# Building a routing table on Trainium2: eight token tiles of marks at once in bfloat16, on VectorE alone

## The chip, the cores and the metric

The kernel runs on one core of one Trainium2 chip. Its engines work side by side, each through its own queue of instructions, and meet only at semaphores: TensorE (matmuls, and weight loads as instructions of their own), VectorE, ScalarE, GpSimd, and SyncE, which only issues transfers here. The metric is the device time of one execution in microseconds; several runs are made, and their median is compared.

## What is computed

One decoder layer over 16 sequences of 256 tokens with 512 features, in float32: a state-space block, a long convolution as cross mixing, and a mixture of experts. The change lies at the start of the last:

```
probs = softmax(logits);  biased = probs + e_score_correction_bias
_, idx = top_k(biased, 2)                       # 12 choices: 8 experts, 4 that pass x through
rw = take_along_axis(probs, idx) * 1.5
w_full = sum(one_hot(idx, 12) * rw[..., None], axis=-2)
act = silu(x @ gate_w[e]) * (x @ up_w[e]);  expert_out[e] = act @ down_w[e]
out = sum_e w_full[e] * expert_out[e] + x * sum(w_full[8:])
```

## The kernel before

The program is a row of stages, `mamba`, `long_conv`, `route`, `experts`, each a block of instructions for every engine. A block ends for all engines together: the next one starts when each has come to its end.

`route` turns the choice of experts into a table. The 4096 tokens are 32 tiles of 128 (`NG`), each with two picks (`TOPK`), so 64 columns q of 128 tokens. The slots of the experts are `TILES` = 72 tiles of 128 places, and each expert's tokens fill whole tiles. For each token and pick VectorE works out its place within a tile (`place_p`) and its tile (`place_t`) from ranks and counts; `ends` is the running sum of the tiles of each expert. Between these stand two by-products for the next stage: `tile_expert`, the expert of each of the 72 tiles (L1670 to L1673, on one partition), and `more`, the number of tile pairs (L1675 to L1677). Nearly every VectorE operation there waits for the one before it (the helper `then`).

Then the table: for each q, `is_place` (128 tokens x 128 places, 1 where the token's place is) and `is_tile` (128 tokens x 72 tiles, the token's number where its tile is) are made from a row of numbers, and TensorE multiplies them into the accumulator `table`, which ends up holding the token number at [place, tile]. All of it is float32, and a float32 matmul of this kernel is two passes. VectorE makes the marks of two columns (L1706, L1707), GpSimd those of every third (L1565, L1566). Four buffers (`DEEP`) hold marks; the maker of column q waits until the matmul of column q - 4 is done. At the end VectorE reads `table` and writes `tokens`, with a dummy row for empty slots (L1711 to L1713).

Meanwhile SyncE issues its transfers in a fixed order: 16 loads of `gate_up` weights, 512 KB each (L1529, L1530), the store of the routing weights (L1533), and 32 stores of x, scaled by ScalarE (L1575), into the output (L1536). Only after the last issue does it come to the end of its block. In `experts`, GpSimd gathers the rows of each tile by `tokens` and adds the results into the output; its first add waits until the stores of x have landed.

Of the kernel before, what the change touches and what calls it, by code (L numbers as in the profile page):

```python
# [15 lines left out]
P = 128  # L16
# [39 lines left out]
def wait_for(eng, sem, value):  # L56

    if isinstance(value, int) and value <= 0:
        return
    eng.wait_ge(sem, value)  # L60


def hold(eng, sem, value, held):

    if isinstance(value, int) and value <= 0:
        return
    eng.wait_ge(sem, value)  # L67
    eng.sem_inc(held, 1)  # L68
# [1391 lines left out]
def route(nc, io, x2, pre, rt):  # L1460


    with ExitStack() as ctx:
        sb = lambda name, shape, dt=F32: ctx.enter_context(nc.sbuf_tensor(name, shape, dt))
        sem = lambda name: ctx.enter_context(nc.semaphore(name))
        DEEP = 4
        before = sb("before", [P, P])
# [19 lines left out]
        counti = sb("counti", [P, NR], I32)  # L1487
        ends = sb("ends", [P, NR])
        zeros = sb("zeros_r", [P, DM])
# [3 lines left out]
        token = sb("token_r", [P, TOPK, NG])  # L1493
        number = sb("number_r", [P, P])
        is_place = sb("is_place", [P, DEEP, P])
        is_tile = sb("is_tile", [P, DEEP, TILES])
        tilee = sb("tilee", [1, TILES])
        pp = ctx.enter_context(nc.psum_tensor("prefix", [P, 512], F32))
# [8 lines left out]
        step = sem("r_step")  # L1507
        marked_place, marked_pool, table_mm = sem("marked_place"), sem("marked_pool"), sem("table_mm")
        cleared = sem("cleared_r")
        weighed, w_stored = sem("weighed"), sem("w_stored")  # L1510

        ZERO_SHARE, PLACED = 24, 69

        def on_gpsimd(q):
            return q % 3 == 2

# [26 lines left out]
        def _(pool):  # L1543
# [6 lines left out]
                           allow_small_or_imprecise_dtypes=True).then_inc(const_set, 1)  # L1550
            nc.gpsimd.iota(token[:], [[0, TOPK], [P, NG]], base=1, channel_multiplier=1,
                           allow_small_or_imprecise_dtypes=True).then_inc(const_set, 1)
            nc.gpsimd.iota(number[:], [[1, P]], base=0, channel_multiplier=0,
                           allow_small_or_imprecise_dtypes=True).then_inc(const_set, 1)
            pool.wait_ge(const_set, 7)
# [3 lines left out]
            flat_token = token[:].rearrange("p k h -> p (k h)")  # L1559
            hold(pool, step, PLACED, pool_held)  # L1560
            for q in range(TOPK * NG):
                if not on_gpsimd(q):
                    continue
                wait_for(pool, table_mm, q - DEEP + 1)
                nc.gpsimd.tensor_scalar(is_place[:, q % DEEP, :], number[:], place_p[:, q:q + 1], None, ALU.is_equal).then_inc(marked_pool, 1)  # L1565
                nc.gpsimd.tensor_scalar(is_tile[:, q % DEEP, :], number[:, 0:TILES], place_t[:, q:q + 1], flat_token[:, q:q + 1],  # L1566
                                        ALU.is_equal, ALU.mult).then_inc(marked_pool, 1)

# [9 lines left out]
        @block.tensor  # L1578
        def _(pe):
            pe.wait_ge(const_set, 8)  # L1580

            pe.wait_ge(marks_ready, 1)
            flat = marked[:].rearrange("p h e -> p (h e)")
            nc.tensor.matmul(pp[:, 0:NG * NR], before[:], flat, start=True, stop=True)
            nc.tensor.matmul(pc[:, 0:NG * NR], ones[:], flat, start=True, stop=True).then_inc(counted, 1)


            for q in range(TOPK * NG):
                if on_gpsimd(q):
                    pe.wait_ge(marked_pool, 2 * (q // 3 + 1))  # L1590
                else:
                    pe.wait_ge(marked_place, 2 * (q - q // 3 + 1))
                nc.tensor.matmul(table[:, 0:TILES], is_place[:, q % DEEP, :], is_tile[:, q % DEEP, :], start=q == 0,
                                 stop=q == TOPK * NG - 1).then_inc(table_mm, 1)

        @block.vector
        def _(dve):
# [18 lines left out]
            dve.wait_ge(const_loaded, 16)  # L1616
            dve.wait_ge(const_set, 8)
            b = bias[:]
            then(nc.vector.tensor_tensor(biased[:], probs[:], over(b, 0, [list(b.ap[0]), [0, NG], [1, NE]]), ALU.add))
            for k in range(TOPK):  # L1620

# [44 lines left out]
            then(nc.vector.tensor_copy(count[:], counti[:]))  # L1666
            then(nc.vector.tensor_tensor_scan(ends[:], count[:], zeros[:, 0:NR], 0.0, ALU.add, ALU.add))

            tileno = number[0:1, 0:TILES]
            then(nc.vector.tensor_scalar(tilee[:], tileno, ends[0:1, 0:1], None, ALU.is_ge))  # L1670
            for e in range(1, NR - 1):
                then(nc.vector.scalar_tensor_tensor(tilee[:], tileno, ends[0:1, e:e + 1], tilee[:], ALU.is_ge, ALU.add))
            then(nc.vector.tensor_copy(rt["tile_expert"][:], tilee[:]))  # L1673

            then(nc.vector.tensor_scalar(rt["more"][:], ends[0:1, NR - 1:NR], 1.0, None, ALU.add))  # L1675
            then(nc.vector.tensor_scalar(rt["more"][:], rt["more"][:], 1, None, ALU.arith_shift_right))
            then(nc.vector.tensor_scalar(rt["more"][:], rt["more"][:], 2, -1, ALU.max, ALU.add))  # L1677
            then(nc.vector.tensor_tensor(ends[:], ends[:], count[:], ALU.subtract))

# [4 lines left out]
            then(nc.vector.tensor_copy(rank_flat, ranki[:, 0, :]))  # L1684
            n = ends[:]
            then(nc.vector.tensor_tensor(rank_t[:], ranki[:, 1, :].rearrange("p (h e) -> p h e", e=NR),
# [11 lines left out]

            flat_token = token[:].rearrange("p k h -> p (k h)")

            assert done == PLACED, done
            for q in range(TOPK * NG):
                if on_gpsimd(q):
                    continue
                wait_for(dve, table_mm, q - DEEP + 1)
                nc.vector.tensor_scalar(is_place[:, q % DEEP, :], number[:], place_p[:, q:q + 1], None, ALU.is_equal).then_inc(marked_place, 1)  # L1706
                nc.vector.tensor_scalar(is_tile[:, q % DEEP, :], number[:, 0:TILES], place_t[:, q:q + 1], flat_token[:, q:q + 1],  # L1707
                                        ALU.is_equal, ALU.mult).then_inc(marked_place, 1)
# [273 lines left out]
```

## Time and profile before

| | us |
|---|---|
| median of three runs | 1800.82 (1800.57 to 1803.28) |
| the profiled execution | 1802.44 |
| its span, first to last instruction | 1800.7 |
| `route`, from 1458.5 to 1520.5 of the span | 62 |
| of it the marks, 1487.6 to 1519.4 | 31.9 |
| `experts`, from 1520.5 to the end | 280 |

All other times below are of the profiled execution, in us from the start of its span. TensorE has two clock levels, 1.2 and 2.4 GHz; the profile gives the granted clock as a share of the higher.

### The profile page before, as it was taken

Reading aid. Unit: us, or ns where it says so; the run is one execution under the profiler, and the core shown is the slowest. Engines: PE = TensorE matmul, PEld = TensorE weight load, DVE = VectorE, ACT = ScalarE, POOL = GpSimd, SP = SyncE. Lnnn points to the kernel's source line nnn. Section 1 sums busy time; section 2 is a strip of 40 time slices with the busy share of each in tenths; the row PEclk is TensorE's granted clock in tenths of the full one; section 3 lists DMA queues with packets and bytes.
Section 4 is the critical chain, followed back from the end, with each engine's and each line's share of the span. In section 5 each row is a group of like instructions: output and inputs, shape, how many; then the busy total and the mean of one; then the engine's idle time right before and its main releaser. Section 6 shows DMA issues by size and latency. Waiting matters only on the chain. (4 is left out here: it accounts for less than half of the span.)

```text
span 1800.7 us, 30384 instructions
## 1 busy us (share of the span) xinstructions
PE 1552.2 (86%) x8720; PEld 1132.3 (63%) x8721; DVE 1187.2 (66%) x2321; ACT 898.2 (50%) x2052; POOL 941.7 (52%) x1101
## 2 busy tenths in 40 slices
PE   4699999999999989999973889999998837999994
PEld 3678878787878878877852455566565536434441
DVE  5587877887778977789834898889886665000000
ACT  3575766666666767667643434444433342322221
POOL 0144444544445434444453787878776406566653
PEclk9799999999999999999996999999998855999997
DMA  5222122222122221222217111222242166344442
GB/s 177 82 85 91 57 93 97 96 90 91 59 105 92 99 93 55 95 96 96 79 41 241 51 48 44 66 72 62 78 118 84 65 208 218 69 77 76 79 74 47
DMA packets 104505, 164.01 MB, mean 91 GB/s; under 512 B 30208, under 2 KB 56832, under 8 KB 104128
## 3 DMA queue, kind: packets, MB, share of 16 engines
q1 hardware_dynamic: 86224, 126.39, 21.6%
q0 software_dynamic: 9376, 19.55, 6.2%
q10 hardware_dynamic: 8784, 16.78, 2.5%
q8 instruction: 36, 0.59, 0.1%
q14 instruction: 85, 0.70, 0.1%
HBM read 125.91 MB, written 35.74 MB: 90 GB/s over the span
## 5 line engine op out<-in xcount | busy, mean ns | idle before, releaser
L1415 PE MATMUL conv_whole<-kv,toep 128*128 128x512 f32 x640 | 357.3, 641 | 24.0 <-DVE prods L1301 24.0
L820 PE MATMUL ring<-xn_hi,win_hi 128*128 128x256 f32 x1088 | 326.4, 300 | 5.1 <-DVE xn_lo L606 2.6
L820 PE MATMUL ring<-xn_lo,win_hi 128*128 128x256 f32 x1088 | 312.6, 287 | 0.0
L820 PE MATMUL ring<-xn_hi,win_lo 128*128 128x256 f32 x1088 | 311.7, 287 | 0.0
L377 POOL TENSOR_TENSOR yz<-ysum,zs 128x256 f32<-128x256 f32 x128 | 120.2, 939 | 311.9 <-DVE ysum L713 311.9
L619 DVE SCALAR_TENSOR_TENSOR xc<-xraw,convw,xc 128x256 f32<-128x256 f32 x384 | 239.1, 687 | 0.0
L1417 PEld LDWEIGHTS conv_half<-kv,toep 128*128 128x128 f32 x640 | 126.0, 197 | 161.9 <-issue 161.9
L820 PEld LDWEIGHTS ring<-xn_hi,win_hi 128*128 128x128 f32 x1088 | 212.1, 195 | 21.4 <-issue 12.0
L820 PEld LDWEIGHTS ring<-xn_lo,win_hi 128*128 128x128 f32 x1088 | 212.8, 196 | 0.8
L820 PEld LDWEIGHTS ring<-xn_hi,win_lo 128*128 128x128 f32 x1088 | 211.8, 195 | 0.0
L487 ACT ACTIVATE mix<-mix,cum_neg 128x256 f32<-128x256 f32 (+1 forms) x512 | 183.9, 442 | 5.6 <-POOL mix L398 5.3
L381 POOL TENSOR_TENSOR yz_lo<-yz,yz_hi 128x256 fp32r<-128x256 f32 x128 | 105.3, 822 | 153.3 <-ACT sq L500 153.3
L1858 DVE TENSOR_TENSOR act_e<-sg,gate_up_p 128x256 f32<-128x256 f32 x36 | 15.2, 421 | 235.0 <-ACT sg L1833 235.0
L1318 DVE TENSOR_REDUCE ot<-prods 128x128 f32<-128x1408 f32 x64 | 167.0, 2610 | 2.0
L1880 PE MATMUL gate_up_p<-gate_up,xgt 128*128 x288 | 139.8, 609 | 13.1 <-issue 13.1
L499 ACT CAST yz_hi<-yz 128x256 fp32r<-128x256 f32 x128 | 51.6, 403 | 185.7 <-POOL yz L377 184.3
L705 DVE TENSOR_TENSOR mix<-mix,gmask 128x768 f32<-128x768 f32 x128 | 136.3, 1076 | 11.7 <-ACT mix L487 10.9
L398 POOL TENSOR_SCALAR_AFFINE_SELECT mix<-mix 128x512 f32<-128x512 f32 x128 | 87.3, 705 | 64.7 <-DMA mix<-sums 64.7
L1130 POOL TENSOR_TENSOR kv<-ke 128x1536 f32<-128x1536 f32 x32 | 110.5, 3453 | 14.7 <-DMA ke<-in_ctx 13.7
L1415 PEld LDWEIGHTS conv_whole<-kv,toep 128*128 128x128 f32 x640 | 101.0, 199 | 25.7 <-DVE prods L1301 25.7
L1140 POOL TENSOR_TENSOR prods<-prods 128x384 f32<-128x384 f32 x64 | 64.0, 1001 | 97.7 <-DVE prods L1311 97.6
L872 PE MATMUL res<-wout_hi,yz_hi 128*128 128x512 f32 x256 | 108.2, 423 | 7.5 <-DVE xr L677 3.9
(253 smaller groups left out, 3363.7 us busy)
## 6 DMA issues: line engine op xcount, KB each, us to landing
mix<-sums SPq DMA_DIRECT2D x64, 768.0 KB, 4.4
xt<-in_x SPq DMA_DIRECT2D x16, 512.0 KB, 3.6
xr<-in_x SPq DMA_DIRECT2D x16, 512.0 KB, 3.8
x<-xr SPq DMA_DIRECT2D x16, 512.0 KB, 2.8
ke<-in_ctx SPq DMA_DIRECT2D x32, 256.0 KB, 4.0
toep<-padded SPq DMA_DIRECT2D x32, 256.0 KB, 3.8
xn<-xn_b ACTq DMA_DIRECT2D x32, 256.0 KB, 2.0
out<-x SPq DMA_DIRECT2D x32, 256.0 KB, 3.5
```

The costliest lines, as they stand in the source:

```text
L377: nc.gpsimd.tensor_tensor(yz[:, k % 2, :], ysum[:, k % 2, :], zs[:, k, :], ALU.mult).then_inc(yz_ready, 1)
L381: nc.gpsimd.tensor_tensor(yz_lo[:, k % 2, :], yz[:, k % 2, :], yz_hi[:, k % 2, :].bitcast(F32), ALU.subtract).then_inc(ylo_ready, 1)
L487: last = nc.scalar.activation(mix[:, h, a:b], mix[:, h, a:b], ACT.Exp, bias=cum_neg[:, t * NH + h:t * NH + h + 1])
L619: nc.vector.scalar_tensor_tensor(tile(c, u), xraw[:, c, tap:tap + SEQ], convw[:, c, tap:tap + 1], tile(c, u), ALU.mult, ALU.add).then_inc( ...
L705: nc.vector.tensor_tensor(pair, pair, over(g0, 0, [list(g0.ap[0]), [0, 2], [1, SCAN]]), ALU.mult).then_inc(mixed_by, 1)
L820: mm = nc.tensor.matmul(out, l[a], r[b], start=i == 0, stop=i == len(pairs) - 1)
L872: mm = nc.tensor.matmul(res[t][:], y[:, t * P:(t + 1) * P], w, start=k == 0 and i == 0, stop=k == KI - 1 and i == 2)
L1130: nc.gpsimd.tensor_tensor(kv[:, u, :, GB:WB].rearrange("p m (s g) -> p m s g", g=GB), rows, moved, ALU.mult).then_inc(kv_ready, 1)
L1318: nc.vector.tensor_reduce(ot[:, u, lb, :], over(r0, 0, [part_r, [1, GB], [GB, RSUM]]), AX.X, ALU.add).then_inc(sum_dve, 1)
L1415: nc.tensor.matmul(yw[lb][:], toep[:, u, (lb - mb) * P:(lb - mb + 1) * P], kv[:, u, mb, 0:WB], start=mb == 0, stop=mb == lb)
L1417: mm = nc.tensor.matmul(yh[lb % 2][:, 0:HB], toep[:, u, (lb - mb) * P:(lb - mb + 1) * P], kv[:, u, mb, WB:SB], start=mb == 0, stop=mb == lb)
L1880: mm = nc.tensor.matmul(pg[u][:], xgt[:, u, k, :], rt["gate_up"][:, e, k, :], start=k == 0, stop=k == KD - 1)
```

## The change

Eight columns q are marked at once, in eight batches, with two buffers of a batch. Numbers, places and tiles are cast to bfloat16 first. One VectorE operation makes `is_tile` of eight columns (128 x 576), one `is_place` (128 x 1024); both compare a row of numbers, read eight times over, with eight keys, each read along a whole row. A token number does not fit bfloat16, so it is split in two parts that do: `height` (the token tile, 0 to 31) and `within` (1 to 128). Two further operations multiply `is_tile` by each and put them side by side in `worth`, so the matmul has 144 columns, not 72, in bfloat16. The reader puts both halves together again. GpSimd makes no marks; it now works out the expert numbers by seven comparisons and six additions on one partition, and `more` and the cast to `tile_expert` go behind the marks. A copy `starts` takes the place of overwriting `ends`.

```diff
-        DEEP = 4
+        AT_ONCE, DEEP = 8, 2
...
+        is_place = sb("is_place", [P, DEEP, AT_ONCE, P], BF16)
+        is_tile = sb("is_tile", [P, DEEP, AT_ONCE, TILES], BF16)
+        worth = sb("worth", [P, DEEP, AT_ONCE, 2, TILES], BF16)
...
+            tileno = number[0:1, 0:TILES]
+            total, one = tilee[:, 0, :], tilee[:, 1, :]
+            pool.wait_ge(ends_ready, 1)
+            nc.gpsimd.tensor_scalar(total, tileno, ends[0:1, 0:1], None, ALU.is_ge).then_inc(tile_step, 1)
+            for e in range(1, NR - 1):
+                nc.gpsimd.tensor_scalar(one, tileno, ends[0:1, e:e + 1], None, ALU.is_ge).then_inc(tile_step, 1)
+                pool.wait_ge(tile_step, 2 * e)
+                nc.gpsimd.tensor_tensor(total, total, one, ALU.add).then_inc(tile_step, 1)
+                pool.wait_ge(tile_step, 2 * e + 1)
...
             for q in range(TOPK * NG):
-                if on_gpsimd(q):
-                    pe.wait_ge(marked_pool, 2 * (q // 3 + 1))
-                else:
-                    pe.wait_ge(marked_place, 2 * (q - q // 3 + 1))
-                nc.tensor.matmul(table[:, 0:TILES], is_place[:, q % DEEP, :], is_tile[:, q % DEEP, :], start=q == 0,
-                                 stop=q == TOPK * NG - 1).then_inc(table_mm, 1)
+                g, u, i = q // AT_ONCE, q // AT_ONCE % DEEP, q % AT_ONCE
+                if i == 0:
+                    pe.wait_ge(marked_at, MARKS * (g + 1))
+                nc.tensor.matmul(table[:, 0:2 * TILES], is_place[:, u, i, :], worth[:, u, i, :, :].rearrange("p w t -> p (w t)"),
+                                 start=q == 0, stop=q == TOPK * NG - 1).then_inc(table_mm, 1)
...
+            then(nc.vector.tensor_copy(number_b[:], number[:]))
+            then(nc.vector.tensor_copy(height_b[:], height[:].rearrange("p k h -> p (k h)")))
...
+            then(nc.vector.tensor_copy(place_b[:], place_p[:]))
+            then(nc.vector.tensor_copy(tile_b[:], place_t[:]))
+
+            def against(numbers, keys, g, n):
+
+                a, b = numbers[:, 0:n], keys[:, g * AT_ONCE:(g + 1) * AT_ONCE]
+                return over(a, 0, [list(a.ap[0]), [0, AT_ONCE], [1, n]]), over(b, 0, [list(b.ap[0]), [1, AT_ONCE], [0, n]])
+
+            for g in range(BATCHES):
+                u = g % DEEP
+                wait_for(dve, table_mm, AT_ONCE * (g - DEEP + 1))
+                nc.vector.tensor_tensor(is_tile[:, u, :, :], *against(number_b[:], tile_b[:], g, TILES), ALU.is_equal).then_inc(marked_at, 1)
+                nc.vector.tensor_tensor(is_place[:, u, :, :], *against(number_b[:], place_b[:], g, P), ALU.is_equal).then_inc(marked_at, 1)
+                dve.wait_ge(marked_at, MARKS * g + 1)
+                _, high = against(number_b[:], height_b[:], g, TILES)
+                nc.vector.tensor_tensor(worth[:, u, :, 0, :], is_tile[:, u, :, :], high, ALU.mult).then_inc(marked_at, 1)
+                nc.vector.tensor_scalar(worth[:, u, :, 1, :], is_tile[:, u, :, :], within[:, 0:1], None, ALU.mult).then_inc(marked_at, 1)
...
             dve.wait_ge(table_mm, TOPK * NG)
-            then(nc.vector.tensor_scalar(empty[:], table[:, 0:TILES], 0.0, dummy[:, 0:1], ALU.is_equal, ALU.mult))
-            then(nc.vector.scalar_tensor_tensor(rt["tokens"][:, 0:TILES], table[:, 0:TILES], -1.0, empty[:], ALU.add, ALU.add))
+            then(nc.vector.tensor_copy(low_part[:], table[:, TILES:2 * TILES]))
+            then(nc.vector.scalar_tensor_tensor(found[:], table[:, 0:TILES], float(P), low_part[:], ALU.mult, ALU.add))
+            then(nc.vector.tensor_scalar(empty[:], found[:], 0.0, dummy[:, 0:1], ALU.is_equal, ALU.mult))
+            then(nc.vector.scalar_tensor_tensor(rt["tokens"][:, 0:TILES], found[:], -1.0, empty[:], ALU.add, ALU.add))
```

VectorE behind the counts of each expert, before: `ends` is the running sum, `tilee` the expert numbers on one partition.

```order
L1667 SCALAR_TENSOR_TENSOR ends<-count,zeros_r 128x8
L1670 TENSOR_SCALAR tilee<-number_r,ends 1x72
L1672 SCALAR_TENSOR_TENSOR tilee<-number_r,ends,tilee 1x72 x6
L1673 CAST tile_expert<-tilee 1x72
L1675 TENSOR_SCALAR more<-ends 1x1
L1676 TENSOR_SCALAR more<-more 1x1
L1677 TENSOR_SCALAR more<-more 1x1
L1678 TENSOR_TENSOR ends<-ends,count 128x8
L1681 CAST ranki<-rank 128x256
```

The same place now:

```order
L1680 SCALAR_TENSOR_TENSOR ends<-count,zeros_r 128x8
L1682 TENSOR_TENSOR starts<-ends,count 128x8
L1685 CAST ranki<-rank 128x256
L1686 TENSOR_SCALAR ranki<-ranki 128x256
L1687 TENSOR_SCALAR ranki<-ranki 128x256
```

The expert numbers went to GpSimd, the pair count behind the marks.

VectorE at the step from the places to the marks, before; the last two rows follow each other 43 times.

```order
L1694 TENSOR_REDUCE place_t<-work 128x32
L1695 TENSOR_REDUCE col_r<-pick 128x32
L1696 SCALAR_TENSOR_TENSOR place_t<-col_r,place_t 128x32
L1706 TENSOR_SCALAR is_place<-number_r,place_p 128x128
L1707 TENSOR_SCALAR is_tile<-number_r,place_t,token_r 128x72
```

The same place now; the last four rows stand eight times.

```order
L1700 SCALAR_TENSOR_TENSOR place_t<-col_r,place_t 128x32
L1703 CAST place_b<-place_p 128x64
L1704 CAST tile_b<-place_t 128x64
L1714 TENSOR_TENSOR is_tile<-number_b,tile_b 128x576
L1715 TENSOR_TENSOR is_place<-number_b,place_b 128x1024
L1718 TENSOR_TENSOR worth<-is_tile,height_b 128x8x72
L1719 TENSOR_SCALAR worth<-is_tile,within_r 128x8x72
```

86 marking operations with one tensor input became 32 longer ones, 24 of them with two.

GpSimd behind its constants, before; the last two rows stand 21 times.

```order
L1551 IOTA token_r 128x64
L1553 IOTA number_r 128x128
L1556 AFFINE_SELECT before<-before 128x128
L1565 TENSOR_SCALAR is_place<-number_r,place_p 128x128
L1566 TENSOR_SCALAR is_tile<-number_r,place_t,token_r 128x72
```

The same place now; the last two rows stand six times.

```order
L1561 IOTA height_r 128x64
L1563 IOTA within_r 128x1
L1565 IOTA number_r 128x128
L1568 AFFINE_SELECT before<-before 128x128
L1574 TENSOR_SCALAR tilee<-number_r,ends 1x72
L1576 TENSOR_SCALAR tilee<-number_r,ends 1x72
L1578 TENSOR_TENSOR tilee<-tilee 1x72
```

GpSimd's marks are gone, and it starts on `ends`, not on the places.

## Rows read from the trace of the kernel before

**Rows 1.** Busy time by stretch: length, each engine's busy us (count), clock, DMA, GB/s.

```profile
1487.50:1519.50 32.00, 30.35 (x128) 28.14 (x128) 20.94 (x88) 7.72 (x11) 25.24 (x42) 0.50 0.81 267
...
1530.00:1533.00 3.00, 3.00 (x6) 1.17 (x5) 0.00 (x0) 1.54 (x2) 1.68 (x3) 0.63 0.32 89
```

**Rows 2.** Timeline, one round: start, us, engine, line, output<-inputs, [idle before <-releaser].

```profile
1508.24 2.64 PEld L1593 LDWEIGHTS table<-is_tile,is_place 128*128 128x128 f32 x12 [0.28 <-POOL is_tile L1566]
...
1508.84 0.61 POOL L1566 TENSOR_SCALAR is_tile<-number_r,place_t,token_r 128x72 f32<-128x72 f32 x1
1508.98 0.33 DVE L1706 TENSOR_SCALAR is_place<-number_r,place_p 128x128 f32<-128x128 f32 x1 [0.69 <-PE table L1593]
1509.24 0.30 DVE L1707 TENSOR_SCALAR is_tile<-number_r,place_t,token_r 128x72 f32<-128x72 f32 x1
1509.46 0.27 DVE L1706 TENSOR_SCALAR is_place<-number_r,place_p 128x128 f32<-128x128 f32 x1
...
1511.16 2.64 PEld L1593 LDWEIGHTS table<-is_tile,is_place 128*128 128x128 f32 x12 [0.28 <-POOL is_tile L1566]
```

**Rows 3.** Timeline, the end of the stage and the start of the next.

```profile
1517.60 0.61 POOL L1566 TENSOR_SCALAR is_tile<-number_r,place_t,token_r 128x72 f32<-128x72 f32 x1
...
1518.00 0.31 DVE L1707 TENSOR_SCALAR is_tile<-number_r,place_t,token_r 128x72 f32<-128x72 f32 x1
1519.44 0.29 DVE L1711 TENSOR_SCALAR empty_slot<-table,dummy_row 128x72 f32<-128x72 f32 x1 [1.14 <-PE table L1593]
...
1520.03 0.23 DVE L1713 TENSOR_SCALAR tokens<-zeros_r,dummy_row 128x2 int32<-128x2 f32 x1
1520.53 0.21 POOL L1754 MEMSET ident_e<- 128x128 f32 x1 [2.32 <-POOLq L1463]
...
1522.88 1.23 POOL L1765 DMA_INDIRECT xg<-xn,idcur  x1 [0.95 <-POOL idcur L1762]
```

**Rows 4.** Timeline of SyncE's queue, its 32 stores of x merged.

```profile
1482.83 27.26 SPq L1536 DMA_DIRECT2D out<-x  x32
```

**Rows 5.** SyncE at the stage's end: its wait (total, times, longest), and its arrival.

```profile
SPq L1463 <- PEq L1463: 10.1, 1, 10.1
...
L1463 SPq COMPARE_BRANCH  x1: 38/38/38, 1510.2 to 1510.2; - x1
```

**Rows 6.** Busy time by stretch, for the transfers: the last two columns.

```profile
1461.00:1512.00 51.00, 25.15 (x102) 22.68 (x103) 39.29 (x139) 22.66 (x32) 20.07 (x34) 0.50 1.06 342
...
1513.00:1516.00 3.00, 2.92 (x14) 2.72 (x14) 1.93 (x8) 0.00 (x0) 2.48 (x5) 0.50 0.00 0
```

**Rows 7.** Timeline of GpSimd, ahead of its first scattered add.

```profile
1541.29 0.18 POOL L1781 COPY idout<-tokens 128x1 int32<-128x1 int32 x1 [3.82 <-ACT yt L1822]
```

**Rows 8.** Timeline of VectorE from the running sum to the first mark.

```profile
1477.93 0.25 DVE L1670 TENSOR_SCALAR tilee<-number_r,ends 1x72 f32<-1x72 f32 x1
1478.21 1.87 DVE L1672 SCALAR_TENSOR_TENSOR tilee<-number_r,ends,tilee 1x72 f32<-1x72 f32 x6
...
1480.11 0.18 DVE L1673 CAST tile_expert<-tilee 1x72 int32<-1x72 f32 x1
...
1480.86 0.17 DVE L1678 TENSOR_TENSOR ends<-ends,count 128x8 f32<-128x8 f32 x1
...
1487.57 0.29 DVE L1706 TENSOR_SCALAR is_place<-number_r,place_p 128x128 f32<-128x128 f32 x1
```

**Rows 9.** VectorE's groups by shape, 1455 to 1525: busy us, mean ns, idle.

```profile
L1623 DVE TENSOR_TENSOR work<-biased,col_r 128x384 f32<-128x384 f32 x2 | 1.1, 558 | 0.1
...
L1693 DVE TENSOR_TENSOR work<-pick,rank_t 128x256 f32<-128x256 f32 x2 | 0.8, 425 | 0.1
...
L1661 DVE TENSOR_TENSOR rank<-prefix,carry 128x256 f32<-128x256 f32 x1 | 0.6, 594 | 0.0
...
L1684 DVE CAST rank<-ranki 128x256 f32<-128x256 int32 x1 | 0.3, 293 | 0.0
...
L1645 DVE TENSOR_SCALAR var_r<-var_r 128x32 f32<-128x32 f32 x1 | 0.2, 180 | 0.0
```

More of the change, by code:

```diff
@@ L1488, in route @@
         ends = sb("ends", [P, NR])
+        starts = sb("starts", [P, NR])
         zeros = sb("zeros_r", [P, DM])
@@ L1492, in route @@
         place_t = sb("place_t", [P, TOPK * NG])
-        token = sb("token_r", [P, TOPK, NG])
+        height = sb("height_r", [P, TOPK, NG])
+        within = sb("within_r", [P, 1])
         number = sb("number_r", [P, P])
-        is_place = sb("is_place", [P, DEEP, P])
-        is_tile = sb("is_tile", [P, DEEP, TILES])
-        tilee = sb("tilee", [1, TILES])
+        number_b = sb("number_b", [P, P], BF16)
+        height_b = sb("height_b", [P, TOPK * NG], BF16)
+        place_b = sb("place_b", [P, TOPK * NG], BF16)
+        tile_b = sb("tile_b", [P, TOPK * NG], BF16)
+        is_place = sb("is_place", [P, DEEP, AT_ONCE, P], BF16)
+        is_tile = sb("is_tile", [P, DEEP, AT_ONCE, TILES], BF16)
+        worth = sb("worth", [P, DEEP, AT_ONCE, 2, TILES], BF16)
+        low_part = sb("low_part", [P, TILES])
+        found = sb("found", [P, TILES])
+        tilee = sb("tilee", [1, 2, TILES])
         pp = ctx.enter_context(nc.psum_tensor("prefix", [P, 512], F32))
@@ L1550, in _ @@
                            allow_small_or_imprecise_dtypes=True).then_inc(const_set, 1)
-            nc.gpsimd.iota(token[:], [[0, TOPK], [P, NG]], base=1, channel_multiplier=1,
+            nc.gpsimd.iota(height[:], [[0, TOPK], [1, NG]], base=0, channel_multiplier=0,
+                           allow_small_or_imprecise_dtypes=True).then_inc(const_set, 1)
+            nc.gpsimd.iota(within[:], [[0, 1]], base=1, channel_multiplier=1,
                            allow_small_or_imprecise_dtypes=True).then_inc(const_set, 1)
@@ L1554, in _ @@
                            allow_small_or_imprecise_dtypes=True).then_inc(const_set, 1)
-            pool.wait_ge(const_set, 7)
+            pool.wait_ge(const_set, 8)
             nc.gpsimd.affine_select(out=before[:], in_=before[:], compare_op=ALU.is_gt, fill=0.0, base=0,
                                     pattern=[[1, P]], channel_multiplier=-1).then_inc(const_set, 1)
[L1559 to L1567, printed above, removed]
+            tileno = number[0:1, 0:TILES]
[7 more added lines that the diff above has]
+                pool.wait_ge(tile_step, 2 * e + 1)
         @block.scalar
@@ L1579, in _ @@
         def _(pe):
-            pe.wait_ge(const_set, 8)
+            pe.wait_ge(const_set, 9)
             pe.wait_ge(marks_ready, 1)
@@ L1666, in _ @@
             then(nc.vector.tensor_copy(count[:], counti[:]))
[L1667 to L1678, printed above, removed]
+            nc.vector.tensor_tensor_scan(ends[:], count[:], zeros[:, 0:NR], 0.0, ALU.add, ALU.add).then_inc(ends_ready, 1)
+            dve.wait_ge(ends_ready, 1)
+            then(nc.vector.tensor_tensor(starts[:], ends[:], count[:], ALU.subtract))
             rank_flat = rank[:].rearrange("p h e -> p (h e)")
@@ L1684, in _ @@
             then(nc.vector.tensor_copy(rank_flat, ranki[:, 0, :]))
-            n = ends[:]
+            n = starts[:]
             then(nc.vector.tensor_tensor(rank_t[:], ranki[:, 1, :].rearrange("p (h e) -> p h e", e=NR),
@@ L1696, in _ @@
                 then(nc.vector.scalar_tensor_tensor(at_t, col[:], float(TILES), at_t, ALU.mult, ALU.add))
[L1699 to L1708, printed above, removed]
+            then(nc.vector.tensor_copy(place_b[:], place_p[:]))
@@ L1710, in _ @@
+            then(nc.vector.tensor_scalar(rt["more"][:], ends[0:1, NR - 1:NR], 1.0, None, ALU.add))
+            then(nc.vector.tensor_scalar(rt["more"][:], rt["more"][:], 1, None, ALU.arith_shift_right))
+            then(nc.vector.tensor_scalar(rt["more"][:], rt["more"][:], 2, -1, ALU.max, ALU.add))
+            dve.wait_ge(tile_step, TILE_STEPS)
+            then(nc.vector.tensor_copy(rt["tile_expert"][:], tilee[:, 0, :]))
             dve.wait_ge(table_mm, TOPK * NG)
-            then(nc.vector.tensor_scalar(empty[:], table[:, 0:TILES], 0.0, dummy[:, 0:1], ALU.is_equal, ALU.mult))
```

12 lines of the change are left out of this document (7 added, 5 removed).

## The prediction

> **What bounds the kernel now.** I read the stretch of the routing table first, then who is late at its end, then the single operations. The table of stretches shows that from 1487.5 to 1519.5 us nothing but marks runs, beside ScalarE's scaling of x, which ends first: VectorE is busy 20.9 of 32 us, GpSimd 25.2, TensorE 30.4, and TensorE's granted clock is 0.50, its lower level of 1.2 GHz [rows 1]. The timeline of one round of six token tiles repeats every 2.92 us (1508.24 to 1511.16). In it TensorE's weight loads, two for each tile since the data are float32, run 2.64 us for 12, that is 0.22 us a pass, and then wait 0.28 us for GpSimd's last mark; VectorE in its turn waits 0.69 us for TensorE [rows 2]. So TensorE bounds the round, with a buffer ring of four that lets it run dry once per round, and 64 tiles take 64/6 x 2.92 = 31.1 us. The last mark ends at 1518.31, the table is read at 1519.44, and VectorE is done at 1520.03 + 0.23 = 1520.26; GpSimd begins the next stage at 1520.53 and its first gather at 1522.88 [rows 3].
>
> Next to this chain runs another: SyncE. It has to issue 32 stores of x to the output before it may leave the stage. Its issues take from 1482.83 to 1510.09 [rows 4]. It then waits 10.1 us at the end of the stage, where it has arrived at 1510.2 [rows 5]. Those issues go at the pace of the transfers: from 1461 to 1512 the DMA engines are busy throughout and move 342 GB/s, and from 1513 nothing moves [rows 6]. **So what the change can win is capped at 10.1 us**, however fast marks become. No later work is tied to a fixed moment: the first scattered add, which needs the stores landed, comes at 1541.29 and waits for ScalarE [rows 7]. Whatever the stage ends earlier, the expert stage begins earlier.
>
> **The change part by part**, on VectorE's own time line, from the start of the first mark, 1487.57 before [rows 8].
>
> 1. Two casts more ahead of the choice of experts. One-input rows give 0.180 us for 32 columns and 0.293 for 256 [rows 9], thus 0.50 ns a column: 0.23 us for 128 and 0.20 for 64, with 0.04 us between dependent operations, 0.50 us together. They delay everything behind them by that, TensorE's two prefix matmuls and ScalarE's scaling of x too; the stores of x do not feel it, since they are paced by the transfers.
> 2. Expert numbers and pair count leave the chain: 1477.93 to 1480.86 [rows 8], minus 2.93 us. The subtraction that stood behind them stays.
> 3. Two casts of 64 columns ahead of the marks: 0.47 us with their gaps.
> 4. GpSimd now works on the expert numbers, in 13 operations, while VectorE prepares the places. Its mark of 72 columns took 0.61 us [rows 2]; 13 of these are 8 us at most, from about 1478.5 to 1487, and VectorE asks for the result after its last mark some 20 us later. So the wait costs nothing; if that cover were gone, up to 8 us. What the trace does not show is VectorE's slowing beside GpSimd in that stretch. Its mark of 128 columns took 0.27 to 0.33 us beside GpSimd [rows 2], so 0 to 0.06 us for some 20 operations, 0 to 1.2 us in all, nothing below zero as before GpSimd was idle there. I take 0.30, as only part of them meets one.
>    The first mark therefore starts at 1487.57 + 0.50 - 2.93 + 0.47 + 0.30 = 1485.91.
> 5. Marks: eight rounds of four operations in bfloat16. No row shows a 2-byte operation. The rows with two inputs take 0.558 us for 384 columns and 0.425 for 256, so 0.156 fixed plus 1.04 ns a column, and the first of these reads one value again and again along its inner columns, as the keys of the marks do [rows 9]. The trace holds a rate of half that per column only where one tensor is read. So for two inputs the ends are 0.5 and 1.04 ns (above that see the rival that ends slower), and I take 1.04, the value of the rows of the same form: 576 columns 0.76 us, 1024 columns 1.22. The one-input product by the token's place, 576 columns: at the one-input rate of float32 0.50 us, at the two-input rate 0.80, and below not under its fixed 0.20. I take 0.35, half the slope of the one-input row, as an element is half as large. Neighbours that do not wait start 0.07 to 0.08 us before the other has ended (0.30 us long, 0.22 apart [rows 2]), so I subtract 0.08 from each: 0.68 + 1.15 + 0.68 + 0.27 = 2.78 us a round, 8 rounds 22.2 us. The new wait for is_tile has is_place ahead of it, and the wait for TensorE concerns the round before last, so both are met. Last mark: 1485.91 + 22.24 + 0.08 = 1508.23.
>    The Trainium skill has a rule here that speaks against what bfloat16 might promise (Vector Engine (DVE) Microarchitecture Reference, 5.1 Performance modes): a two-input operation doubles its rate only if every operand is 2-byte with an inner step of one, and one element read 16 times over ran at single rate. By it the two-input marks cost what I take; by the page's quadruple rate for a one-input operation the product would be 0.35 us. No run here shows either yet.
> 6. TensorE: one pass a tile, not two, 144 columns, not 72. The pass of 0.22 us [rows 2] is the nearest row; two of them (0.44) are the upper end and a pass at the full clock (0.11) the lower. Twice the columns at half the passes over 2-byte data, so I take 0.22: 1.76 us a round, beside VectorE's 2.78. Only the last round is on the path, 1.76 us, and 0.35 us to the reader: before, GpSimd's last mark ended at 1518.21, two tiles of 0.44 us follow it, to 1519.09, and the table was read at 1519.44 [rows 3]. Together 2.11. Beside it lie pair count and the expert cast, 0.75 us. Table ready to read: 1510.34.
> 7. Reading the table: three operations took 0.82 us [rows 3]; five, two of them from the matmul's banks, at 0.23 to 0.29 each with gaps: 1.33. VectorE is done at 1511.67, and SyncE has been there since 1510.2, so VectorE stays the last, by a little.
>
> Sum: 1520.26 - 1511.67 = **8.6 us less**. The profiled execution took 1802.44 us with a span of 1800.70, the median of the three runs is 1800.82; the sum is taken from the span and applied to the median: 1800.82 - 8.6 = **1792.2 us**. The 1.62 us between that execution and the median are left as they are.
>
> **Rivals.**
>
> *Two-input marks at 0.5 ns a column.* 0.38 + 0.61 + 0.38 + 0.27 = 1.64 us, less than TensorE's 1.76, so a round is about 1.8 and the table is read by 1503.6. Then SyncE is last and the cap holds: 10.1 us, 1790.7. For it: half-size elements. Against it: no two-input row under 1.04 ns.
>
> *No overlap and a slow product.* 0.76 + 1.23 + 0.76 + 0.80 + 0.08 = 3.63 us a round, 6.8 us more than in the sum: 1.8 us won, 1799.0. For it: strided output of the product. Against: the overlap stands in every round now.
>
> *TensorE bounds the rounds*, 0.44 us a tile: 3.52 a round, done near 1518.5, 1799.1. Against it: half the passes.
>
> *Slower than before: 2-byte columns at the price of the slowest row.* The addition with a strided input took 0.594 us for 256 columns [rows 9], 1.71 ns a column. If all four marks paid that, a round is 1.06 + 1.83 + 1.06 + 1.10 = 5.05 us, 18.2 us more than in the sum, 9.6 us slower than before: 1810.4. It decides from 3.85 us a round. Against it: the marks' inputs lie in a row or stand still.
>
> *The stage ends early and the end does not move.* The expert stage begins with TensorE at its lower level, and from 1530 to 1533 the mean is 0.63, so the rise falls there [rows 1]; if the clock rose later after the first gather than now, or gathers met the last stores (landed by 1513, the new first gather about 1514), some of it would come back. All of it: 1800.8. Against: nothing there waits for a fixed time. A few tenths of it are in the range.
>
> **How the numbers follow.** Forecast 0.60, double rate 0.20, slow marks 0.08, TensorE 0.04, end not moved 0.04, slower 0.04. A measurement of this kernel tells about 0.2%, 3.6 us, from no change, so faster means under 1797.2: forecast, double rate and part of the slow marks, 0.84; same 0.12; slower 0.04. The range goes from the cap with 1 us of scatter, 1789.7, to 1797.0, where four fifths and a little more lie; the forecast's own range is 1790.2 to 1794.5.
>
> **What would show it.** In the profile after: two-input marks of 0.76 and 1.23 us (or 0.46 and 0.69 for the first rival); rounds of 2.8 us; weight loads 0.22 us apart with TensorE idle between rounds at 0.50; the first mark near 1485.9; the end of VectorE near 1511.7 with SyncE's wait at the stage's end down from 10.1 to about 1.5 us (GpSimd or VectorE waiting for SyncE would be the first rival); the rest of the span shifted unchanged. It is wrong if rounds pass 3.5 us, if SyncE arrives elsewhere than 1510, or if the expert stage is longer than the 280 us it lasts now.

## The result, and the profile after

| us | before | after |
|---|---|---|
| median of 4 runs each | 1800.69 (1798.89 to 1803.28) | 1788.92 (1788.40 to 1791.65) |
| ratio, with its 95% interval | | 0.9937 (0.9919 to 0.9954) |
| the profiled execution | 1802.44 | 1791.65 |
| its span | 1800.7 | 1788.6 |
| `route` | 1458.5 to 1520.5: 62.0 | 1455.5 to 1508.1: 52.6 |
| `experts` | 280.2 | 280.5 |

The change is faster, by 11.8 us in these runs; 8.6 was forecast, and the median lies 0.8 us below the range's low end, 1789.7. In the two traces 9.4 us of the difference lie in `route`, the stage that was changed. Of the 12.1 us by which the spans differ, 3.0 lie ahead of it, in stages that the change does not touch; whether those belong to the change is the first question for the experiments.

The round of marks that answers to [rows 2], from the timeline of the profile after (start, us, engine, line, operation, output<-inputs, [idle before <-releaser]); it stands eight times. In these lines PE is TensorE's matmuls, PEld its weight loads, DVE VectorE, ACT ScalarE, POOL GpSimd and SP SyncE; the last line shows only the first three of the next eight loads, as the window ends there:

```profile
1483.17 0.76 DVE L1714 TENSOR_TENSOR is_tile<-number_b,tile_b 128x576 bf16<-128x576 bf16 x1
1483.85 1.22 DVE L1715 TENSOR_TENSOR is_place<-number_b,place_b 128x1024 bf16<-128x1024 bf16 x1
1484.98 0.75 DVE L1718 TENSOR_TENSOR worth<-is_tile,height_b 128x576 bf16<-128x576 bf16 x1
1485.65 0.36 DVE L1719 TENSOR_SCALAR worth<-is_tile,within_r 128x576 bf16<-128x576 bf16 x1
1485.93 0.75 DVE L1714 TENSOR_TENSOR is_tile<-number_b,tile_b 128x576 bf16<-128x576 bf16 x1
1486.07 0.85 PEld L1604 LDWEIGHTS table<-worth,is_place 128*128 128x128 bf16 x8 [15.06 <-DVE worth L1719]
...
1488.82 0.25 PEld L1604 LDWEIGHTS table<-worth,is_place 128*128 128x128 bf16 x3 [1.90 <-DVE worth L1719]
```

A round takes 1485.93 - 1483.17 = 2.76 us for eight columns, where it took 2.92 for six. Not one of VectorE's operations waits. TensorE's eight weight loads end after 0.85 us, and 1.90 us then pass without one until the next `worth`. So the bound has moved from TensorE to VectorE. The stretch of marks says the same, in the window that answers to [rows 1] (length, then busy us of PE, PEld, DVE, ACT, POOL, the granted clock, DMA share, GB/s):

```profile
1483.00:1506.00 23.00, 8.64 (x62) 6.61 (x63) 22.77 (x37) 9.78 (x14) 0.00 (x0) 0.50 1.06 342
```

VectorE is busy 22.77 of 23 us, and TensorE's granted clock stays at 0.50, its lower level. The end of the stage, which answers to [rows 3]:

```profile
1504.92 0.36 DVE L1719 TENSOR_SCALAR worth<-is_tile,within_r 128x576 bf16<-128x576 bf16 x1
...
1505.33 0.85 PEld L1604 LDWEIGHTS table<-worth,is_place 128*128 128x128 bf16 x8 [1.90 <-DVE worth L1719]
...
1505.72 0.18 DVE L1725 CAST tile_expert<-tilee 1x72 int32<-1x72 f32 x1
1506.59 0.23 DVE L1728 COPY low_part<-table 128x72 f32<-128x72 f32 x1 [0.69 <-PE table L1604]
...
1507.68 0.23 DVE L1732 TENSOR_SCALAR tokens<-zeros_r,dummy_row 128x2 int32<-128x2 f32 x1
1508.18 0.20 POOL L1773 MEMSET ident_e<- 128x128 f32 x1 [26.23 <-POOLq L1463]
...
1510.61 1.20 POOL L1784 DMA_INDIRECT xg<-xn,idcur  x1 [0.95 <-POOL idcur L1781]
```

From the end of the last mark, 1505.28, to the reading of the table there are 1.31 us, and VectorE is done at 1507.91. And SyncE at the stage's end, which answers to [rows 5]: its wait (total, times, longest), then its arrival (duration in ns, start).

```profile
SPq L1463 <- PEq L1463: 0.6, 1, 0.6
```

```profile
L1463 SPq COMPARE_BRANCH  x1: 38/38/38, 1507.4 to 1507.4; - x1
```

SyncE comes 51.9 us after the stage's start, as before (51.7), and its wait has gone from 10.1 us to 0.6. Hardly anything is left of it: the two chains now end together.

### The profile page after: what moved, and what is told of

It reads as the page before. It is cut to its first block and busy times, and to the rows that moved or that the text cites. A ratio compares the mean times of both kernels' runs of the same rounds, so it can differ in the third digit from the quotient of the medians.

```text
span 1788.6 us, 30175 instructions
## 1 busy us (share of the span) xinstructions
PE 1524.9 (85%) x8656; PEld 1106.7 (62%) x8657; DVE 1187.3 (66%) x2266; ACT 897.7 (50%) x2052; POOL 921.5 (52%) x1073
## 5 line engine op out<-in xcount | busy, mean ns | idle before, releaser
L499 ACT CAST yz_hi<-yz 128x256 fp32r<-128x256 f32 x128 | 51.6, 403 | 185.1 <-POOL yz L377 183.7
```

## The experiments

All are variants of the kernel after, except the runs of the kernel before itself. Runs that were timed together, on one chip, share their runs of the kernel before: 31 for the first two below, the float32 marks and the expert numbers, and 13, on a second chip, for the third profile, the unit steps and the late stores. The two single runs of the kernel before were on a third.

### Both kernels again: how much of the 11.8 us is the change

Two theories for the 3 us ahead of `route`: chance, or a layout of the program that shortens the earlier stages too. The kernel before, once more:

> The kernel before, unchanged, to see what two executions of the same program differ by. The question is the 2.9 us that the changed kernel was ahead when its routing stage began (1455.6 us after the start of its span, against 1458.5), in stages that the change does not touch. Theory A, scatter: the clock of TensorE falls to its lower level at other moments in each execution, so here too the routing stage begins elsewhere than 1458.5, by 1 us or more, and the stage itself lasts 62.0 us again. Theory B, the program: something in the new program makes the earlier stages faster, and this one begins at 1458.5 within 0.5 us. Time by both 1800.7, ratio 1.000.

The kernel after, once more:

> The changed kernel, unchanged. Theory A, scatter: its routing stage begins elsewhere than 1455.6 by 1 us or more and lasts 52.5 us again, 9.5 less than before, and with more runs the time comes to about 9.5 to 11 us under before. Theory B, the program: it begins at 1455.6 within 0.5 us, and the time is 12 us under before.

Measured: the kernel before against itself 1802.41 us over 12 runs, ratio 1.0002 (0.9986 to 1.0017), which is what a comparison gives where there is no difference. The kernel after 1790.99 over 12 runs (1786.59 to 1798.00), against 1800.04 over 31 (1795.68 to 1807.76): ratio 0.9955 (0.9937 to 0.9973), that is 8.1 us won, between 4.9 and 11.3. `route` took 62.0 us and 52.6, as in the first two traces, from 1458.4 and from 1454.0: in the kernel before the start stayed, as the second theory says, in the kernel after it moved by 1.5 us, as the first says. A third profile of the kernel after:

> The changed kernel once more, for the scatter of the stages ahead of the routing stage. So far the routing stage began at 1455.5 and 1454.0 in it, and at 1458.5 and 1458.4 in the kernel before. Scatter: it begins anywhere from 1453 to 1461 and lasts 52.5. Program: at 1455 within 1 us.

It took 1791.25 us over 4 runs, ratio 0.9958 (0.9928 to 0.9988), and its profiled execution only 1781.7. Its `route` has the usual 52.6 us, but starts at 1446.2, so the earlier stages were 9.3 us shorter than in the first profile of the same program. The four runs of this set, one program on one chip, have spans from 1779.7 to 1796.3 us. The chance theory then asks for the same in the kernel before:

> The kernel before, unchanged, once more, for where its routing stage starts. Theory (scatter ahead of the stage): the start moves by several us between executions of one program, here too, as it did after the change (1446.2 to 1455.5), while the stage keeps its 62.0 us. Rival (the change shortens the earlier stages through the program's layout): before starts at 1458.4 to 1458.5 each time, as in its two profiles so far.

> As the run ahead of it: theory, a start several us away from 1458.5 in at least one of the two, stage 62.0; rival, 1458.5 within 0.5 again.

Here it missed: `route` starts at 1457.8 and 1457.6, each within 1 us of 1458.5, and again lasts 62.0 us (single runs of 1801.66 and 1801.80 us; a third run beside them, not traced, took 1797.19). Four profiles of the kernel before agree within 0.9 us on that start; those of the kernel after have 1455.5, 1454.0 and 1446.2. The five variants below, which change nothing ahead of `route`, start it between 1453.3 and 1460.5 us, two of them later than any profile of the kernel before. From the profiles alone a shift by the program's layout is not excluded. The timed runs speak against it. The spans of the 12 runs of the kernel after have a mean of 1790.0 us, those of the 43 runs of the kernel before on the same chip 1799.6: 9.6 us. `route` gives 9.4 and `experts` takes some 0.8 back (280.5, 281.5 and 280.9 us in three profiles, against 280.0 to 280.5 in four), so about 1.0 is left for the earlier stages, while the difference of these two means is itself uncertain by a standard error of 1.4 us (standard deviations of 4.4 and 3.2). And the scatter is in the kernel before too, between runs that were timed and not traced: 12 us from the fastest to the slowest of 31. It goes with TensorE's clock: of the 43, the 11 with a mean granted clock of 0.933 or less have a mean span of 1803.1 us, the 14 with 0.936 or more 1797.0. So by these estimates the change itself is worth 8 to 10 us, where the interval of the timed runs alone allows 4.9 to 11.3, and two to four of the first 11.8 were the luck of four runs. One thing stays open: between span and time lie 1.7 to 1.8 us in every run of the kernel before, but about 3 to 3.8 in 5 of the 12 of the kernel after, outside what a trace shows.

### Float32 marks: what the halves of the change are worth

Here everything stays, eight columns at once and no GpSimd marks, but the marks are float32.

```diff
-        number_b = sb("number_b", [P, P], BF16)
+        number_b = sb("number_b", [P, P])
...
-        is_place = sb("is_place", [P, DEEP, AT_ONCE, P], BF16)
+        is_place = sb("is_place", [P, DEEP, AT_ONCE, P])
...
-        worth = sb("worth", [P, DEEP, AT_ONCE, 2, TILES], BF16)
+        worth = sb("worth", [P, DEEP, AT_ONCE, 2, TILES])
```

> The changed kernel with its number, key and mark tiles in float32; nothing else differs. It tells what bfloat16 itself gives. Theory: nothing on VectorE's two-input marks, which stay at 0.76 and 1.22 us, 0.14 us on the product by the token's place (0.50, not 0.36), but all of TensorE's share: a tile is two passes of 0.22 to 0.24 us again, 3.5 to 3.8 us a round, so TensorE bounds the rounds, and the stage lasts 27.6 + 2.9 + 8 rounds of 3.5 to 3.8 + 1.9 = 60.5 to 63 us; time about 8 to 10.5 us over the changed kernel. Rival: half-size elements are what made the marks short; then the two-input marks are longer than 0.76 and 1.22 us here.

1796.76 us over 10 runs, ratio 0.9973 (0.9956 to 0.9990); `route` from 1457.6 to 1513.9, 56.3 us, where 60.5 to 63 were expected; the time lies 5.8 us over the 1790.99 of the kernel after, where 8 to 10.5 were expected. VectorE's part came as expected: from the timeline of that run, the first round, the third (where VectorE waits for TensorE) and the fourth.

```profile
1485.23 0.76 DVE L1714 TENSOR_TENSOR is_tile<-number_b,tile_b 128x576 f32<-128x576 f32 x1
1485.90 1.22 DVE L1715 TENSOR_TENSOR is_place<-number_b,place_b 128x1024 f32<-128x1024 f32 x1
...
1487.70 0.52 DVE L1719 TENSOR_SCALAR worth<-is_tile,within_r 128x576 f32<-128x576 f32 x1
...
1488.27 6.13 PEld L1604 LDWEIGHTS table<-worth,is_place 128*128 128x128 f32 x32 [15.20 <-DVE worth L1719]
...
1492.52 0.76 DVE L1714 TENSOR_TENSOR is_tile<-number_b,tile_b 128x576 f32<-128x576 f32 x1 [1.40 <-PE table L1604]
...
1495.57 2.01 PEld L1604 LDWEIGHTS table<-worth,is_place 128*128 128x128 f32 x16 [1.16 <-DVE worth L1719]
```

The two-input marks cost 0.76 and 1.22 us in float32 as in bfloat16, so bfloat16 wins nothing on them; on the product it wins 0.52 - 0.36 = 0.16 us a round. TensorE was late only once, by 1.40 us, because its clock did not stay where the theory had left it. The windows of that run, same columns as above:

```profile
1487.00:1490.00 3.00, 1.73 (x7) 1.73 (x8) 3.00 (x6) 3.00 (x6) 0.00 (x0) 0.50 1.19 112
1490.00:1493.00 3.00, 3.00 (x16) 3.00 (x15) 1.60 (x4) 3.00 (x5) 0.00 (x0) 0.55 1.04 400
1493.00:1496.00 3.00, 2.05 (x17) 1.84 (x16) 3.00 (x5) 1.85 (x3) 0.00 (x0) 1.00 1.05 404
1496.00:1499.00 3.00, 2.33 (x19) 2.11 (x18) 3.00 (x6) 0.00 (x0) 0.00 (x0) 1.00 1.05 395
```

TensorE ran without a gap in the second window, and at its end the granted clock rises from 0.50, its lower level, to 1.00, the higher. From then on sixteen passes take 2.01 us and TensorE waits for VectorE. So float32 loses 3.7 us to bfloat16 in this stage (56.3 against 52.6): 1.40 for the one wait, 1.1 for eight rounds of 2.90 in place of 2.76, and 1.1 at the end, where 2.38 us pass between the last mark and the reading of the table (1510.03 to 1512.41) and not 1.31. Had the clock stayed at 0.50, a pass would have gone on at 1.73 / 8 = 0.22 us, as in [rows 2], and a round of sixteen would have been 3.5 us, TensorE's: that is the case that had been expected. As the clock went here, 5.7 of the 9.4 us come from fewer and longer marks and from what left the chain, not from the type; of these 5.7 the next variant finds 1.7 for the expert numbers, and the rest was not taken apart.

### Expert numbers back on VectorE

The seven comparisons and six additions go back ahead of the places, as in the kernel before; nothing else moves.

```diff
+            tileno, total = number[0:1, 0:TILES], tilee[:, 0, :]
+            then(nc.vector.tensor_scalar(total, tileno, ends[0:1, 0:1], None, ALU.is_ge))
+            for e in range(1, NR - 1):
+                then(nc.vector.scalar_tensor_tensor(total, tileno, ends[0:1, e:e + 1], total, ALU.is_ge, ALU.add))
```

> The changed kernel with the expert numbers worked out on VectorE as before (one comparison and six fused steps, 2.35 us with the gaps) ahead of the places; GpSimd does nothing there. Theory: 2.35 us come back, but VectorE's preparation of the places, which in the changed kernel took 7.0 us beside GpSimd from the first cast of ranks to the last place, takes 6.5 again, so VectorE ends 1.8 us later and the stage lasts 54.3 us; the time rises by 1.8. Rival, no hindrance between the two engines: the preparation stays at 7.0 us and the stage lasts 54.9.

1793.74 us over 6 runs, ratio 0.9944 (0.9919 to 0.9969); `route` 54.3 us, 1.7 more than after and as expected; SyncE waits 2.4 us. The move is thus worth 1.7 us in the trace, too little for the timed runs to tell. It also measures what GpSimd costs VectorE. From the timeline of the kernel after, VectorE beside GpSimd's expert numbers:

```profile
1475.69 0.32 DVE L1685 CAST ranki<-rank 128x256 int32<-128x256 f32 x1
1476.02 0.56 POOL L1576 TENSOR_SCALAR tilee<-number_r,ends 1x72 f32<-1x72 f32 x1
...
1476.67 0.33 POOL L1578 TENSOR_TENSOR tilee<-tilee 1x72 f32<-1x72 f32 x1
...
1477.71 0.52 DVE L1695 TENSOR_TENSOR work<-pick,rank 128x256 f32<-128x256 f32 x1
...
1478.27 0.42 DVE L1696 TENSOR_REDUCE place_p<-work 128x32 f32<-128x256 f32 x1
...
1482.49 0.19 DVE L1700 SCALAR_TENSOR_TENSOR place_t<-col_r,place_t 128x32 f32<-128x32 f32 x1
```

The same with GpSimd idle, from the variant:

```profile
1482.76 0.29 DVE L1680 CAST ranki<-rank 128x256 int32<-128x256 f32 x1
...
1484.54 0.42 DVE L1690 TENSOR_TENSOR work<-pick,rank 128x256 f32<-128x256 f32 x1
1484.99 0.42 DVE L1691 TENSOR_REDUCE place_p<-work 128x32 f32<-128x256 f32 x1
...
1489.06 0.19 DVE L1695 SCALAR_TENSOR_TENSOR place_t<-col_r,place_t 128x32 f32<-128x32 f32 x1
```

From the first to the end of the last: 6.99 us beside GpSimd, 6.49 without. The price is 0.50 us, and it falls on some forms only: an operation with two tensors of 256 columns takes 0.43 to 0.53 for 0.42, a cast 0.32 and 0.38 for 0.29, and a reduction 0.42 in both. The Trainium skill (SBUF — State Buffer, Who interferes with whom) says of the first and the last form: a VectorE instruction with two inputs in SBUF contends with a GpSimd instruction that reads SBUF, and a reduction never does. The trace agrees on these two.

### Unit steps: the rate of bfloat16, and the cap

The first rival had said: at double rate SyncE's chain is the cap. Here the eight columns lie innermost, so that every operand of the two-input marks has an inner step of one; the row of numbers, each repeated eight times, is made once by ScalarE. TensorE then reads every eighth element.

```diff
-        is_place = sb("is_place", [P, DEEP, AT_ONCE, P], BF16)
+        is_place = sb("is_place", [P, DEEP, P, AT_ONCE], BF16)
...
-                nc.tensor.matmul(table[:, 0:2 * TILES], is_place[:, u, i, :], worth[:, u, i, :, :].rearrange("p w t -> p (w t)"),
+                nc.tensor.matmul(table[:, 0:2 * TILES], is_place[:, u, :, i], worth[:, u, :, :, i].rearrange("p w t -> p (w t)"),
```

> The changed kernel with the marks laid out so that no tensor of a two-input mark stands still along its inner columns: ScalarE spreads the row of numbers eight times into a bfloat16 tile ahead of time, the eight keys run innermost, and TensorE reads its operands with a step of eight elements. Times count from the start of the routing stage; in the changed kernel the first mark is at 27.6, VectorE is done at 52.4, SyncE arrives at 51.9 and the stage lasts 52.5. Theory: the still operand kept the 2-byte marks at single rate, so they now take 0.46 and 0.69 us, not 0.76 and 1.22, a round 1.65 us, and VectorE is done near 43; but SyncE still arrives at 51.9, so the stage lasts 52.0 and the time is that of the changed kernel, 0.5 us less at most. Rival 1: 2-byte two-input marks have no faster rate here; 0.76 and 1.22 again, 52.5. Rival 2: the stepped reads cost TensorE what the marks gain, a pass of 0.22 us or more and rounds of 1.8 us or more. Rival 3: SyncE's arrival is no bound, and the stage ends near 43.

1792.51 us over 6 runs, ratio 0.9952 (0.9937 to 0.9966); `route` from 1453.3 to 1505.3, 52.0 us. From its timeline, the first round, a wait of VectorE, the last passes, the end of VectorE and the next stage:

```profile
1480.99 0.46 DVE L1718 TENSOR_TENSOR is_tile<-number_x,tile_b 128x576 bf16<-128x576 bf16 x1
1481.37 0.69 DVE L1719 TENSOR_TENSOR is_place<-number_x,place_b 128x1024 bf16<-128x1024 bf16 x1
...
1495.56 0.46 DVE L1718 TENSOR_TENSOR is_tile<-number_x,tile_b 128x576 bf16<-128x576 bf16 x1 [0.38 <-PE table L1608]
...
1497.32 1.83 PEld L1608 LDWEIGHTS table<-worth,is_place 128*128 128x128 bf16 x8 [0.27 <-DVE worth L1723]
...
1500.91 0.23 DVE L1736 TENSOR_SCALAR tokens<-zeros_r,dummy_row 128x2 int32<-128x2 f32 x1
1505.34 0.20 POOL L1777 MEMSET ident_e<- 128x128 f32 x1 [25.57 <-POOLq L1463]
```

The marks do run at double rate: (0.69 - 0.46) / 448 columns = 0.51 ns a column, against (1.22 - 0.76) / 448 = 1.03 in the kernel after. But a pass of TensorE over every eighth element takes 1.83 / 8 = 0.23 us, against 0.11, so rounds are 2.1 us and not 1.6, and VectorE ends 47.9 us after the stage's start where 43 were expected. That part missed. In each round VectorE waits 0.38 us for TensorE to free one of the two buffers, and TensorE 0.27 us for VectorE's last mark; so it is not TensorE alone that sets the round, but the ring of two buffers, which TensorE's slower passes lengthen. The cap held: VectorE is done at 1501.14, yet the next stage starts at 1505.34, because SyncE arrives at 1504.9, 51.6 us after the start, and waits only 0.2 us. Of 4.5 us that VectorE won, 0.6 reach the end: against the kernel before, `route` gains 10.0 us, and the cap was 10.1.

### The cap lifted: the last 13 stores in the next stage

```diff
-            for h in range(NG):
+            for h in range(NG - LATER):
...
+        @block.sync
+        def _(sp):
+            for h in range(NG - LATER, NG):
+                sp.dma_start(io["out"][h], x2[:, h, :]).then_inc(rt["out_stored"], 16)
```

> The changed kernel with SyncE's last 13 stores of x moved behind the end of the routing stage, into the expert stage. Theory: SyncE arrives near 43, but VectorE is still last at 52.4, so the stage lasts 52.5 as before; the transfers stand idle for some 9 us and then run beside the first gathers, until 10 to 11 us after the start of the expert stage. The first add comes some 20 us after it, so nothing waits for them: the time is the same, or up to 3 us more where the gathers are slowed. Rival, the stores' issue bounds the changed kernel already: the stage gets shorter by 0.5 us or more and so does the time.

1792.97 us over 6 runs, ratio 0.9955 (0.9939 to 0.9970). SyncE arrives 42.2 us after the start and waits 10.2 us, and `route` keeps its 52.6: with VectorE as in the kernel after, SyncE does not bound it. `experts` takes 283.0 us, 1.5 to 2.5 more than in the three profiles of the kernel after (280.5 to 281.5). Both edits together:

> Both edits together, the unit-step marks and the 13 late stores. Theory (two chains end the stage, VectorE's marks and SyncE's stores, and each alone hides what is taken from the other): the stage ends at 43 to 45, 8 to 9 us earlier than in the changed kernel, the first gathers meet the stores and lose 0 to 3 us of it, and the time is 5 to 9 us under the changed kernel. Rival, marks unsped: as the stores alone, no gain. Rival, the gathers or the first add wait for the late stores: the stage ends early and the expert stage is longer by as much.

1793.09 us over 6 runs, ratio 0.9954 (0.9938 to 0.9970): no gain over the kernel after, which took 1791.25 in the same set, where 5 to 9 us were expected. `route` does come down to 48.1 us, 4.5 less, set by VectorE at 47.9 and so by TensorE's stepped reads (43 to 45 were expected). But `experts` takes 283.5 us, 2.0 to 3.0 more than in the profiles of the kernel after. Its start, from the timeline, with the stores of x now in it:

```profile
1504.53 9.17 SPq L1781 DMA_DIRECT2D out<-x  x13
...
1506.89 1.20 POOL L1796 DMA_INDIRECT xg<-xn,idcur  x1 [0.95 <-POOL idcur L1793]
...
1512.27 1.09 PE L1903 MATMUL xg_turned<-ident_e,xg 128*128 128x128 f32 x4 [9.43 <-DMA xg<-xn,idcur]
...
1528.34 0.18 POOL L1812 COPY idout<-tokens 128x1 int32<-128x1 int32 x1 [4.66 <-ACT yt L1853]
```

The same in the first profile of the kernel after:

```profile
1514.23 1.09 PE L1891 MATMUL xg_turned<-ident_e,xg 128*128 128x128 f32 x4 [7.75 <-DMA xg<-xn,idcur]
...
1528.57 0.18 POOL L1800 COPY idout<-tokens 128x1 int32<-128x1 int32 x1 [3.48 <-ACT yt L1841]
```

From the issue of the first gather to TensorE's first use of its rows 5.4 us pass (1506.89 to 1512.27), against 3.6 (1510.61 to 1514.23); and the first scattered add is prepared 23.8 us after the next stage starts, against 20.5 (21.6 and 21.3 in the other two profiles). The gathers share the DMA engines with 13 stores of x: between the two moments those are busy 0.97 of the time, against 0.25. The rest of the delay goes with TensorE's clock, which stays at 0.50 for 15.4 us of this stage, against 11.0, 13.2 and 12.7 in the kernel after. So what `route` gave is lost again, all but some 2 us, which the timed runs cannot tell from nothing.

## Why the prediction was right, and where it failed

The sum, step by step, in us from the start of `route` (1458.5 before, 1455.5 after):

| step | predicted | measured |
|---|---|---|
| first mark starts | 27.4 | 27.7 |
| a round | 2.78 | 2.76 |
| last mark ends | 49.7 | 49.8 |
| table is read | 51.8 | 51.1 |
| VectorE is done | 53.2 | 52.4 |
| SyncE arrives | 51.7 | 51.9 |
| the stage's gain | 8.6 | 9.4 |

**Items 1 to 4** came out within 0.3 us. GpSimd's hindrance is 0.50 us and not the 0.30 taken, inside its bounds of 0 and 1.2; the wait for the expert numbers cost nothing, since GpSimd was done with them at 1481.95, 24 us before they were read.

**Item 5** held in each of its four terms: 0.76, 1.22, 0.75 and 0.36 us against 0.76, 1.22 (1.23 with the rounding in the last part), 0.76 and 0.35. The last was partly luck: it took a fixed 0.20 us, but the rows it quotes give 0.180 - 32 x 0.0005 = 0.16, and 0.31 for the product. That the slope of float32 rows carries over to bfloat16 was the choice on which the sum rested, and the float32 variant shows it: the same operations take the same time in either type. The rule of the Trainium skill that was weighed against the trace (Vector Engine (DVE) Microarchitecture Reference, 5.1 Performance modes) is borne out by both sides: single rate where one element is read again and again, 0.51 ns a column where every inner step is one.

**Item 6 was mis-sized.** It took 0.22 us a pass, from the nearest row; the chip took 0.85 / 8 = 0.11. The value lay at the lower bound, though for another reason than the one given: not a higher clock, which stayed at 0.50, but bfloat16 itself, since float32 passes took 1.73 / 8 = 0.22 at that clock in the variant. So the way from the last mark to the reading of the table was 1.31 us and not 2.11. These 0.8 us are the error of the sum; what the other steps missed cancels. Of the 3.3 us between the forecast of 1792.2 and the measured 1788.92 they are the smaller part: some 2.5 lie outside `route`, where the prediction had put nothing ("the rest of the span shifted unchanged"), and by the experiments they are mostly scatter.

**The cap**, 10.1 us, was right and is shown by the variant with unit steps. What the forecast left of it is 0.6 us of waiting in place of the 1.5 forecast.

**The step that failed is the range**: "from the cap with 1 us of scatter, 1789.7". The cap bounds the stage; it says nothing of how far a median of a few runs strays. That was to be read from the runs, and three of them, 1800.57 to 1803.28, hid it: 31 runs of the same kernel reach from 1795.7 to 1807.8, and the kernel after gave medians of 1788.92 (4 runs), 1790.99 (12) and 1791.25 (4). The last two lie in the range, within 1.2 us of the forecast; the first lies 0.8 below its low end. With a low end some 3 us under the cap it would have held all three.

**The rivals.** Double rate did not come, as the marks were laid out; with unit steps it came, and then TensorE's passes of 0.23 us lengthened the rounds. "No overlap and a slow product", TensorE at 0.44 us a tile, and the 2-byte columns at 1.71 ns, are refuted by the rows of the round. Of "the stage ends early and the end does not move" a little is true: `experts` took 280.5 to 281.5 us where it had taken 280.0 to 280.5. The prediction had named the way, a clock that rises later after the first gather: in the four profiles of the kernel before it reached 1.00 11.7 us after the start of `experts`, in the three of the kernel after 11.0, 13.2 and 12.7 us after it, and those two with the later rise have the longer `experts`.

## What to carry to other kernels

Look for the second chain that ends beside the one you shorten, and measure its slack first: here it was 10.1 us, the change used 9.4 of it, and two further edits of VectorE's chain and of the stores gained nothing that can be measured. Fewer, longer operations and the work taken off the chain were worth 5.7 us here, the smaller type 3.7, as the clock went: on VectorE's two-input operations bfloat16 paid only where every operand moved by one element, and the layout that allowed this cost TensorE, which then stepped, 1.0 us a round, where VectorE's round had become 1.1 us shorter. And take the scatter of a kernel's time from many runs, or from a second profile, before an edge of a range is set to 1 us.

## What the runs showed of the chip that was not expected

- With float32 marks the stage got the higher clock level in its middle: while TensorE ran through without waiting, the granted clock went from 0.50 to 1.00, and a pass from 0.22 to 0.13 us. With bfloat16 marks it stayed at 0.50 to the stage's end, and the stage was still 3.7 us shorter. Running through was not enough in every case: with unit steps the matmuls too are recorded without a gap, from 1484 to 1499 us, and the clock stayed at 0.50. What decides it stays open.
- A bfloat16 weight load of 128 columns took 0.11 us at the lower level and 0.23 with every operand stepped by eight elements. Which of its two operands costs this was not separated.
- The stages ahead of `route` differed by up to 9.3 us between executions of the same program, with runs at a lower mean granted clock the longer ones; why the clock differs between them stays open.
- With thirteen stores moved beside the gathers the next stage took 1.5 to 3 us longer; TensorE began on its first gathered rows 7.7 and 7.8 us after the start of the stage, where it had been 6.1 in all three profiles of the kernel after.
